# Decoder layer on one core: key norms of the first pair sent within SBUF, value copies of both halves moved behind the second half's norms

## Chip, cores, metric

One Trainium2 chip (trn2), one core. The metric is the device time of one execution in microseconds (us). The kernel before took 251.32 us, the median of 3 runs (251.21 to 253.81).

## What is computed

A decoder layer on x of 8 batches x 128 tokens x 128 features, in fp32: `x + attention(layernorm(x))`, then a cross attention with an exponential gate over a context (4 heads of 32), then a mixture of 8 experts of which each token takes 2. The change is in the preparation of the first part, the attention with 16 heads of 8:

```python
q, k, v = (proj(Wq), proj(Wk), proj(Wv))           # (x @ W.T) cut into 16 heads of 8
qn = sum(q * q, -1);  kn = sum(k * k, -1)          # norms of each query and key
diff_sq = max(qn[:, None] - 2 * q @ k.T + kn[None, :], 0)
ed = sqrt(diff_sq + 1e-8);  ns = qn[:, None] + kn[None, :]
dist = where(ed < .1, taylor(ed, ns), where(ed > 2, asymp(ed, ns), ed * sqrt(1 + c * ns)))
o = softmax(causal(-beta * dist)) @ v
...
x = x + o @ Wo.T
```

## The kernel before, in words

Every engine runs its own list of instructions in the order in which it is written, and waits on semaphores (`wait_ge`). There is no planner: a wait that is not met holds everything behind it on that engine.

**The preparation** works on two halves of 4 batches (the loop `for c in range(NCH)`, NCH = 2, on each engine). For each half:

- VectorE normalises the rows, TensorE transposes them, ScalarE puts the result in `xT`.
- TensorE multiplies by Wq and Wk into the PSUM tile `P1` (lines 1369 to 1371), then by Wv into `P3` (lines 1374 to 1378; 8 matmuls, which the trace lists as 16 records), then by a block matrix that sums the squares to norms, into `P2` (lines 1379 to 1382, 2 matmuls), then a quarter of the rows by Wv again into `PO` (lines 1383 to 1385, which raise `v_full`). All matmul records carry line 1353, that of the helper `mm`.
- ScalarE copies q and k out of `P1` as bf16 parts and as fp32, and squares them (lines 719 to 722), copies the norms twice out of `P2` (lines 731 and 732, `wn_done`) and then the values out of `P3` and `PO` into `vab`, in six copies (lines 738 to 742, which raise `v_done`).
- VectorE splits q, k and their norms into three bf16 parts each (lines 972 to 987). The last are the keys' norms in the tile `nsl`; line 987 raises `split_done`.

`P3` and `PO` have one buffer for both halves, so TensorE waits at line 1374 until ScalarE has copied the values of the first half (`v_done` at 1) before it writes those of the second.

**The stacks.** The scores of a batch are matmuls of stacked parts: `stq` (queries), `stk` (keys, with norms, for the distance) and `stn` (the norms, for ns). A stack is built by transfers over DRAM: SP stores the split parts of a pair of batches (`store_q` line 497, `store_kn` line 506: 4 transfers of q, one of k, one of the keys' norms) to `q_split`, `k_split` and `n_split`, and reads them back rearranged (`load_stack` line 407: per k of 2, two transfers each for `stq`, `stk` and `stn`, lines 416, 421, 427). Each of the six raises `stack_in[k]` by 16, and TensorE waits for 96. For the first pair (`first=True`) SP waits for the stores of q, of k and of the norms, each right before the reads that need it. The order on SP: store the first pair, load both its stacks, store the second pair (line 525), load, and so on; the third and fourth pair belong to the second half.

**The steps.** Behind the preparation, 16 units (one batch, half of the heads) run through a pipeline written out step by step. In step s TensorE makes the ns scores of unit s+1 (`scores(..., sn_, "n1_full")`) and the distance scores of unit s+2 into `P1` (`"d2_full"`, line 1424); ScalarE begins each step with a Relu of `P1` (line 760); VectorE and GpSimd do the selections. GpSimd's `spread` (line 627) copies values within `vab` in steps 0 and 2, after `v_done`. The cross attention of the first half is mixed into the last steps, then come the gates, the router and the experts.

Of the kernel before, what the change touches and what calls it, by code (L numbers as in the profile page):

```python
# [6 lines left out]
B, S, D = 8, 128, 128  # L7
NT = B * S
H, DH = 16, 8
XH, XD = 4, 32  # L10
E, F, FC = 8, 256, 2
CB = 4
NCH = B // CB
# [3 lines left out]
PT_ = PB * S  # L17
# [42 lines left out]
HALF = S // 2  # L60
# [105 lines left out]
def decoder_layer(nc, x, ctx, ctx_t, wq_t, wk_t, wv_t, wo_t, log_c, log_beta, gates_k, gates_b,  # L166
# [7 lines left out]
    with es:  # L174
        def sb(name, shape, dt=fp32):
            return es.enter_context(nc.sbuf_tensor(name, shape, dt))
# [9 lines left out]
        def sem(name):  # L186
            return es.enter_context(nc.semaphore(name))
# [16 lines left out]
        wq_sb, wk_sb, wv_sb, wo_sb = (sb(n, [128, 128]) for n in ("wq_sb", "wk_sb", "wv_sb", "wo_sb"))  # L204
# [24 lines left out]
        xT = sb("xT", [128, NT])  # L229
# [14 lines left out]
        nsl = sb("nsl", [128, NCH, CT], bf16)  # L244
        vab = sb("vab", [128, B, 2, 4, 72])

        sk_, sn_ = ([sb(f"{n}{k}", [128, 4 * PB, 2, S], bf16) for k in range(2)] for n in ("stk", "stn"))
# [62 lines left out]
        P3 = es.enter_context(nc.psum_tensor("P3", [128, 2, 512], fp32))  # L310
# [2 lines left out]


        names = ("cf_in par_in cb_in wqkv_in misc_in ctx_in exp_in stack0 out_done qsplit_done "
                 "q0_stored k0_stored n0_stored hn_done mv0_done mv1_done mv2_done r0_done xn_done tr_full xT_done v_full nrm_full qkf_done "
                 "sq_done v_done wn_done split_b split_c split_done low_done centred vmean_done gc_full coef_done init_done chain_a "
                 "chain_d chain_p d2_full n1_full e2_done l1_done sqn_done wt_done lp_done ds_done pT_done "
                 "shift_done oT_done ge_done da_done sel_done prod_done dist_done nm_done o_copied o_done "
# [6 lines left out]
        sm = {n: sem(n) for n in names}  # L326
        x_in = [sem(f"x_in{c}") for c in range(NCH)]
        stored = [sem(f"stored{p}") for p in range(NP)]
        stack_in = [sem(f"stack_in{k}") for k in range(2)]
# [37 lines left out]
        def wait(eng, name, n):  # L367

            if n is None or (isinstance(n, int) and n <= 0):
                return  # L370
            eng.wait_ge(sm[name], n)
# [28 lines left out]
        def tok(t, c, b=None):  # L400

            return t[:, c * CT:(c + 1) * CT] if b is None else t[:, c * CT + b * S:c * CT + (b + 1) * S]
# [4 lines left out]
        def load_stack(sp, bp, k, first=False):  # L407


            n = bass.ds(bp, 1)  # L410
            half = [slice(j * HALF, (j + 1) * HALF) for j in range(2)]
            if first:
                sp.wait_ge(sm["q0_stored"], 64)
            for j in range(2):
                q = q_dram[n, 2 * j + k].rearrange("a s d g t -> (a s d) (g t)")
                sp.dma_start(sq_[k][half[j], :, :].rearrange("p g t -> p (g t)"), q).then_inc(stack_in[k], 16)
            if first:
                sp.wait_ge(sm["k0_stored"], 16)
            for j in range(2):
                keys = k_dram[n, :, j, k].rearrange("a s d g (b t) -> (a s) d (g b) t", t=S)  # L420
                sp.dma_start(sk_[k][half[j], :, j, :], keys).then_inc(stack_in[k], 16)
            if first:
                sp.wait_ge(sm["n0_stored"], 16)
            for j in range(2):
                last = slice(j * HALF + HALF - DH, (j + 1) * HALF)
                norms = n_dram[n, j, k].rearrange("a d g (b t) -> (a d) (g b) t", t=S)
                sp.dma_start(sn_[k][last, :, j, :], norms).then_inc(stack_in[k], 16)
# [42 lines left out]
        def _(sp):  # L470
# [26 lines left out]
            def store_q(n, done):  # L497
                sp.wait_ge(sm["qsplit_done"], n // 2 + 1)
                sp.wait_ge(sm["low_done"], n // 2 * 2 + 2)
                cols = slice(n % 2 * PT_, (n % 2 + 1) * PT_)  # L500
                for jk in range(4):
                    rows = slice(jk * 32, (jk + 1) * 32)
                    sp.dma_start(q_dram[n, jk].rearrange("s d g t -> (d g) s t"),
                                 split[n // 2][rows, 0, :, cols]).then_inc(done, 16)

            def store_kn(n, k_done, n_done):
                sp.wait_ge(sm["split_done"], n // 2 + 1)
                cols = slice(n % 2 * PT_, (n % 2 + 1) * PT_)
                sp.dma_start(k_dram[n].rearrange("s j k d g t -> (j k d g) s t"),
                             split[n // 2][:, 1, :, cols]).then_inc(k_done, 16)  # L510
                sp.dma_start(n_dram[n].rearrange("j k d g t -> (j k d g) t"), nsl[:, n // 2, cols]).then_inc(n_done, 16)

            def next_stack(bp, k):
# [4 lines left out]


            store_q(0, sm["q0_stored"])  # L520
            store_kn(0, sm["k0_stored"], sm["n0_stored"])
            sp.wait_ge(sm["zeroed"], 1)
            for k in range(2):
                load_stack(sp, 0, k, first=True)
# [154 lines left out]
        def _(act):  # L679
# [32 lines left out]
            for c in range(NCH):  # L712
                wait(act, "split_b", 2 * c)
                wait(act, "nrm_full", 2 * c)
                for s in range(2):

                    act.wait_ge(sm["qk_full"], 2 * c + s + 1)
                    sign = 1.0 if s == 0 else -2.0
                    A(split[c][:, s, 0:3, :] if s == 0 else split[c][:, s, 1:6:2, :],  # L719
                      P1[:, s, :].unsqueeze(1).broadcast_to([128, 3, CT]), ACT.Copy, scale=sign)  # L720
                    A(qkf[:, s, :], P1[:, s, :], ACT.Copy, scale=sign).then_inc(sm["qkf_done"], 1)
                    A(qk_sq[:, s, :], P1[:, s, :], ACT.Square).then_inc(sm["sq_done"], 1)
                if c == 0:
                    evacuate_xT(NO[0, 1], PM[:, :], tok(xT, 1))

                act.wait_ge(sm["coef_done"], 1)
                wait(act, "split_done", c)
                for s in range(2):
                    act.wait_ge(sm["nrm_full"], 2 * c + s + 1)
                    bias = {} if s == 0 else {"bias": col(K_C)}  # L730
                    A(u0[:, s, :], P2[:, s, :], ACT.Identity, scale=coef[:, :], **bias)
                    A(wn[:, s, :], P2[:, s, :], ACT.Identity, scale=coef[:, :], **bias).then_inc(sm["wn_done"], 1)

                act.wait_ge(sm["v_full"], c + 1)
                act.wait_ge(sm["init_done"], 2)
                for k in range(2):
                    v4 = [vab[:, c * CB:(c + 1) * CB, k, n, :].rearrange("p b (h n) -> p b h n", n=DH + 1) for n in range(4)]
                    A(v4[0][:, :, :, 0:DH], P3[:, 0, :].rearrange("p (b k h n) -> p b k h n", b=CB, k=2, h=8)[:, :, k, :, :],
                      ACT.Copy)
                    A(v4[2][96:128, :, :, 0:DH],  # L740
                      PO[96:128, :].rearrange("p (b k h n) -> p b k h n", b=CB, k=2, h=8)[:, :, k, :, :], ACT.Copy)
                    last = A(v4[3][HALF:128, :, 1:8:2, 0:DH],
                             P3[HALF:128, 1, 0:256].rearrange("p (b k h n) -> p b k h n", b=CB, k=2, h=4)[:, :, k, :, :], ACT.Copy)
                last.then_inc(sm["v_done"], 1)
# [606 lines left out]
        def _(pe):  # L1351
            def mm(out_, lhsT, rhs, start=True, stop=True, **more):
                return nc.tensor.matmul(out_, lhsT, rhs, start=start, stop=stop, **more)  # L1353
# [7 lines left out]
            pe.wait_ge(sm["cf_in"], 16)  # L1361
            pe.wait_ge(sm["wqkv_in"], 48)
            others = wv_sb[:, :].rearrange("p (m q n) -> p m q n", m=8, q=2)[:, :, 1, :]
            for c in range(NCH):
                if c == 0:
                    transpose_rows(NO[0, 0], PM)
                pe.wait_ge(sm["xT_done"], NO[0, c] + 1)

                for s, w in enumerate((wq_sb, wk_sb)):
                    wait(pe, "sq_done", 2 * c)  # L1370
                    mm(P1[:, s, :], w[:, :], tok(xT, c)).then_inc(sm["qk_full"], 1)
                if c == 0:
                    transpose_rows(NO[0, 1], PM)
                wait(pe, "v_done", c)
                for b in range(CB):
                    mm(P3[:, 0, b * S:(b + 1) * S], tok(xT, c, b), wv_sb[:, :])
                for b in range(CB):
                    mm(P3[HALF:128, 1, b * 64:(b + 1) * 64], tok(xT, c, b)[:, 0:HALF], others)
                wait(pe, "wn_done", 2 * c)
                for s in range(2):  # L1380
                    pe.wait_ge(sm["sq_done"], 2 * c + s + 1)
                    mm(P2[:, s, :], headblk, qk_sq[:, s, :]).then_inc(sm["nrm_full"], 1)
                for b in range(CB):
                    last = mm(PO[96:128, b * S:(b + 1) * S], tok(xT, c, b)[:, 0:ST], wv_sb[:, :])
                last.then_inc(sm["v_full"], 1)
# [311 lines left out]
```

## Time and profile before

| | us |
|---|---|
| median of 3 runs | 251.32 |
| lowest, highest | 251.21, 253.81 |
| the profiled execution, whole | 252.72 |
| its span, first to last instruction | 250.9 |

All times of rows come from that one profiled execution and count from the start of its span; 1.8 us of its time lie outside the span. A row of a timeline gives the start, the duration, the engine, the line, the operation, the tile written and those read, how many instructions were merged, and in brackets how long the engine had been idle before and what ended that. "DMA stn<-n_split" is a transfer of `n_split` into `stn`; "SPq" is SP's queue while it issues one.

### The profile page before, as it was taken

Reading aid. Unit: us, or ns where it says so; the run is one execution under the profiler, and the core shown is the slowest. Engines: PE = TensorE matmul, PEld = TensorE weight load, DVE = VectorE, ACT = ScalarE, POOL = GpSimd, SP = SyncE. Lnnn points to the kernel's source line nnn. Section 1 sums busy time; section 2 is a strip of 40 time slices with the busy share of each in tenths; the row PEclk is TensorE's granted clock in tenths of the full one; section 3 lists DMA queues with packets and bytes.
Section 4 is the critical chain, followed back from the end, with each engine's and each line's share of the span. In section 5 each row is a group of like instructions: output and inputs, shape, how many; then the busy total and the mean of one; then the engine's idle time right before and its main releaser. Section 6 shows DMA issues by size and latency. Waiting matters only on the chain.

```text
span 250.9 us, 6400 instructions
## 1 busy us (share of the span) xinstructions
PE 196.4 (78%) x2340; PEld 149.9 (60%) x2341; DVE 190.2 (76%) x532; ACT 156.6 (62%) x319; POOL 112.0 (45%) x151
## 2 busy tenths in 40 slices
PE   0697342668586669687898886999999898999995
PEld 0353132456464457475566742588989787898884
DVE  5879879999999999977676489464877853656554
ACT  2399969999999998853464211764565558332320
POOL 9730344685664455626153036002467645744000
PEclk9999955575979785755599677999999999999999
DMA  4304675858394179100003100000000000100001
GB/s 118 95 2 116 158 167 152 213 145 203 92 311 135 36 200 322 41 3 0 4 3 121 48 1 0 3 0 0 0 3 1 1 3 0 42 1 3 0 3 43
DMA packets 28396, 17.49 MB, mean 70 GB/s; under 512 B 11588, under 2 KB 26444, under 8 KB 28108
## 3 DMA queue, kind: packets, MB, share of 16 engines
q1 hardware_dynamic: 28364, 17.08, 24.8%
q8 instruction: 19, 0.31, 0.5%
q14 instruction: 13, 0.11, 0.1%
HBM read 12.09 MB, written 4.98 MB: 68 GB/s over the span
## 4 chain that ended last, share of the span: by engine, by line
PE 45%; DVE 28%; issue 12%; ACT 9%; DMA 4%; SPq 1%; DVEq 1%; ACTq 0%
PE P L1353 30%; PE PO L1353 11%; DVE nm L1031 4%; DVE dist L1072 3%; PE PM L1353 3%; DVE dist_mem L1019 3%; DVE xn L952 2%; DVE dist_mem L1037 2%; DMA k_split<-split_mem 1%; DMA x_sb<-x 1%; DMA stn<-n_split 1%; ACT split_mem L719 1%; ACT dist_mem L796 1%; DVE dist_mem L1012 1%; DVE nm L1064 1%
## 5 line engine op out<-in xcount | busy, mean ns | idle before, releaser
L1314 DVE SCALAR_TENSOR_TENSOR dist_mem<-P,gub,dist_mem 128x512 f32<-128x512 f32 x32 | 23.8, 749 | 24.8 <-ACT dist_mem L874 24.5
L874 ACT ACTIVATE dist_mem<-P,gub 128x512 f32<-128x512 f32 x32 | 21.9, 687 | 30.9 <-PE P L1353 30.9
L608 POOL TENSOR_SCALAR m_gt<-dist_mem 128x640 uint8<-128x640 f32 x16 | 29.2, 1824 | 6.9 <-issue 5.0
L1353 PEld LDWEIGHTS PO<-proj_mem,dist_mem 128*128 128x128 f32 x244 | 29.4, 192 | 1.1 <-DVE ctx_sb L1332 0.2
L1353 PE MATMUL PO<-proj_mem,dist_mem 128*128 128x128 f32 x244 | 30.0, 276 | 0.0
L1353 PE MATMUL P<-xhi,whi 128*128 128x512 f32 x64 | 26.5, 415 | 1.1 <-DVE dist_mem L1314 1.1
L1353 PE MATMUL P<-cf,dist 128*128 128x128 f32 x80 | 22.0, 359 | 6.4 <-ACT shift L802 6.4
L597 POOL TENSOR_TENSOR dist<-dist,cf 128x128 f32<-128x128 f32 x16 | 7.3, 456 | 41.5 <-DVE dist L1072 41.5
L1353 PE MATMUL P<-xhi,wlo 128*128 128x512 f32 x64 | 25.0, 391 | 0.0
L1353 PE MATMUL P<-xlo,whi 128*128 128x512 f32 x64 | 25.0, 391 | 0.0
L658 POOL TENSOR_TENSOR wlo<-wgu,whi 128x512 fp32r<-128x512 f32 x16 | 20.4, 1273 | 3.2 <-POOL whi L655 3.2
L1353 PEld LDWEIGHTS P<-cf,dist 128*128 128x128 f32 x80 | 14.5, 181 | 11.8 <-ACT shift L802 9.4
L1353 PE MATMUL P<-stn,stq 128*32 128x256 bf16 (+3 forms) x256 | 10.7, 307 | 12.5 <-DVE dist_mem L1019 12.5
L655 POOL CAST whi<-wgu 128x512 fp32r<-128x512 f32 x16 | 10.3, 644 | 21.6 <-PE P L1353 21.6
L1353 PE MATMUL P<-shift,cb 128*128 128x128 bf16 x80 | 19.8, 267 | 0.0
L666 POOL TENSOR_TENSOR ctx_sb<-ctx_sb,dist_mem 128x512 f32<-128x512 f32 x8 | 10.4, 1298 | 17.8 <-ACT dist_mem L882 17.8
L1353 PEld LDWEIGHTS P<-stn,stq 128*32 128x32 bf16 x256 | 7.2, 120 | 16.7 <-issue 16.3
L1031 DVE TENSOR_REDUCE nm<-dist 128x2 f32<-128x256 f32 (+1 forms) x64 | 15.4, 303 | 0.8 <-POOL dist L600 0.7
L1353 PE MATMUL P<-stk,stq 128*32 128x256 bf16 (+3 forms) x256 | 10.6, 307 | 5.5 <-DMA stn<-n_split 3.6
L1012 DVE SCALAR_TENSOR_TENSOR dist_mem<-dist_mem,P 128x640 f32<-128x640 f32 x16 | 13.1, 819 | 2.0 <-ACT sqn L785 0.9
L791 ACT ACTIVATE lp<-dist_mem 128x640 f32<-128x640 f32 x16 | 11.8, 736 | 4.4 <-DVE dist_mem L1037 3.9
L1353 PE MATMUL PO<-vab,proj_mem 128*32 128x9 f32 (+1 forms) x896 | 13.4, 191 | 1.2 <-ACT proj_mem L774 1.1
(255 smaller groups left out, 522.1 us busy)
## 6 DMA issues: line engine op xcount, KB each, us to landing
q_split<-split_mem SPq DMA_DIRECT2D x16, 128.0 KB, 2.4
k_split<-split_mem SPq DMA_DIRECT2D x4, 512.0 KB, 3.9
stq<-q_split SPq DMA_DIRECT2D x16, 128.0 KB
stk<-k_split SPq DMA_DIRECT2D x16, 128.0 KB
split_mem<-no_rows SPq DMA_DIRECT2D x1, 1024.0 KB, 5.4
wgu<-gate_w SPq DMA_DIRECT2D x1, 1024.0 KB, 5.8
wgu<-up_w SPq DMA_DIRECT2D x1, 1024.0 KB, 10.0
dist<-no_rows SPq DMA_DIRECT2D x1, 1024.0 KB, 4.9
```

The costliest lines, as they stand in the source:

```text
L608: pool.tensor_scalar(m_gt[:, g.k % 2, :], e2[:, g.k % 2, :], 4.0 - ATT_EPS, None, ALU.is_gt).then_inc(sm["gt_done"], 1)
L655: pool.tensor_copy(hi, w).then_inc(sm["whi_done"], 1)
L658: pool.tensor_tensor(lo, w, hi, ALU.subtract).then_inc(sm["w_ready"], 1)
L666: pool.tensor_tensor(chunk(acc, 0), chunk(acc, 0), yw[:, :, :], ALU.add).then_inc(sm["added"], 1)
L791: A(lp[:, :], prod[:, s.k % 2, :], ACT.Ln, scale=16.0).then_inc(sm["lp_done"], 1)
L874: A(sil[:, f, :], (P1, P2)[f][:, 0, :], ACT.Silu, bias=gub[:, 0, one:one + 1]).then_inc(sm["sil_done"], 1)
L1012: V.scalar_tensor_tensor(da[:, p, :], l1[:, p, :], 2.0, P2f, ALU.mult, ALU.add).then_inc(sm["da_done"], 1)
L1019: V.copy_predicated(wt[:, p, :], m_ge[:, p, :], P2f).then_inc(sm["sel_done"], 1)
L1031: last = V.tensor_reduce(m[:, strip, :], strip_of(d, strip), AX.X, ALU.min, negate=True)
L1072: V.copy_predicated(dist[:, far.k % 4, :], m_gt[:, far.k % 2, :], da[:, far.k % 2, :]).then_inc(sm["dist_done"], 1)
L1314: V.scalar_tensor_tensor(hT[:, z % 2 * 2 + f, :], (P1, P2)[f][:, 1, :], gub[:, 1, one:one + 1], sil[:, f, :], ALU.add, ALU.mult).then_inc( ...
L1353: return nc.tensor.matmul(out_, lhsT, rhs, start=start, stop=stop, **more)
```

## The change

The first pair's norms of the keys are no longer stored to DRAM and read back: `load_stack` with `first=True` begins with two transfers from `nsl` straight into `stn` (both in SBUF), ahead of the wait for the stored queries, and returns before the reads of `n_split`. `store_kn(0)` leaves the norms' store out. The other pairs keep their way.

ScalarE's copies of the values move out of the loop over the halves into a second loop behind it, so it first does q, k and norms of both halves and then the values of both. TensorE keeps the first half's order; in the second half its value matmuls into `P3` come behind the two norm matmuls. Nothing else changes.

```diff
@@ load_stack
             if first:
+                for j in range(2):
+                    rows = slice((2 * j + k) * 32, (2 * j + k + 1) * 32)
+                    last = slice(j * HALF + HALF - DH, (j + 1) * HALF)
+                    sp.dma_start(sn_[k][last, :, j, :], nsl[rows, 0, 0:PT_].rearrange("p (b t) -> p b t", t=S)).then_inc(stack_in[k], 16)
                 sp.wait_ge(sm["q0_stored"], 64)
...
             if first:
-                sp.wait_ge(sm["n0_stored"], 16)
+                return
@@ store_kn
-            def store_kn(n, k_done, n_done):
+            def store_kn(n, k_done, n_done=None):
...
+                if n_done is None:
+                    return
                 sp.dma_start(n_dram[n].rearrange("j k d g t -> (j k d g) t"), nsl[:, n // 2, cols]).then_inc(n_done, 16)
...
-            store_kn(0, sm["k0_stored"], sm["n0_stored"])
+            store_kn(0, sm["k0_stored"])
@@ scalar, in the loop over the halves, behind the norms
+            for c in range(NCH):
                 act.wait_ge(sm["v_full"], c + 1)
                 act.wait_ge(sm["init_done"], 2)
                 for k in range(2):
@@ tensor
+            def values_in(c):
+                wait(pe, "v_done", c)
+                for b in range(CB):
+                    mm(P3[:, 0, b * S:(b + 1) * S], tok(xT, c, b), wv_sb[:, :])
+                for b in range(CB):
+                    mm(P3[HALF:128, 1, b * 64:(b + 1) * 64], tok(xT, c, b)[:, 0:HALF], others)
+
...
-                wait(pe, "v_done", c)
-                for b in range(CB):
-                    mm(P3[:, 0, b * S:(b + 1) * S], tok(xT, c, b), wv_sb[:, :])
-                for b in range(CB):
-                    mm(P3[HALF:128, 1, b * 64:(b + 1) * 64], tok(xT, c, b)[:, 0:HALF], others)
+                if c == 0:
+                    values_in(c)
                 wait(pe, "wn_done", 2 * c)
                 for s in range(2):
                     pe.wait_ge(sm["sq_done"], 2 * c + s + 1)
                     mm(P2[:, s, :], headblk, qk_sq[:, s, :]).then_inc(sm["nrm_full"], 1)
+                if c == 1:
+                    values_in(c)
```

## Rows read from the trace of the kernel before

**Rows 1.** The page, busy time of each engine, share of the span, instructions:

```profile
PE 196.4 (78%) x2340; PEld 149.9 (60%) x2341; DVE 190.2 (76%) x532; ACT 156.6 (62%) x319; POOL 112.0 (45%) x151
```

**Rows 2.** The chain of waits, 15 to 45 us: start, us, what:

```profile
23.01 0.36 DVE nsl L987
...
23.39 3.33 DMA k_split<-split_mem
...
28.11 0.94 SPq L427
...
29.09 2.80 DMA stn<-n_split
...
32.16 0.75 PE P L1353 x15
...
32.94 0.71 ACT dist_mem L760
```

**Rows 3.** SP's timeline, 0 to 60 us: start, us, instruction, tiles, count:

```profile
9.30 3.20 SPq L494 DMA_DIRECT2D stn<-stack_init  x4
...
23.82 0.64 SPq L511 DMA_DIRECT2D n_split<-nsl  x1
24.92 1.36 SPq L416 DMA_DIRECT2D stq<-q_split  x2
26.74 1.33 SPq L421 DMA_DIRECT2D stk<-k_split  x2
...
34.01 1.91 SPq L503 DMA_DIRECT2D q_split<-split_mem  x4
...
44.59 1.91 SPq L503 DMA_DIRECT2D q_split<-split_mem  x4
```

**Rows 4.** ScalarE's timeline, 0 to 75 us: start, us, instruction, idle before:

```profile
21.67 1.45 ACT L719 ACTIVATE split_mem<-P 128x1536 bf16<-128x1536 f32 x1
...
27.64 0.78 ACT L731 ACTIVATE wgu<-P,cf,coef 128x512 bf16<-128x512 f32 x1
...
28.98 0.38 ACT L738 ACTIVATE vab<-P 128x256 f32<-128x256 f32 x1
...
30.84 0.29 ACT L742 ACTIVATE vab<-P 64x128 f32<-64x128 f32 x1
32.94 0.70 ACT L760 ACTIVATE dist_mem<-P 128x640 f32<-128x640 f32 x1 [1.81 <-PE P L1353]
```

**Rows 5.** TensorE's timeline, 0 to 75 us, same columns:

```profile
9.76 2.07 PE L1353 MATMUL P<-xT,wq_sb 128*128 128x512 f32 x2 [0.69 <-ACT xT L705]
...
18.73 1.12 PE L1353 MATMUL P<-xT,wq_sb 128*128 128x512 f32 x2
...
21.70 1.77 PE L1353 MATMUL P<-wv_sb,xT 128*128 128x128 f32 x16 [0.99 <-ACT vab L742]
...
26.48 1.12 PE L1353 MATMUL P<-proj_mem,cf 128*128 128x512 f32 x2 [1.14 <-ACT proj_mem L722]
27.53 1.06 PE L1353 MATMUL PO<-wv_sb,xT 128*32 128x128 f32 x8
```

**Rows 6.** Stretches: engines' busy us (instructions), PEclk (granted TensorE clock), DMA share, GB/s:

```profile
28.60:30.90 2.30, 0.00 (x0) 0.00 (x0) 2.23 (x4) 2.24 (x7) 0.20 (x1) 1.00 0.54 122
31.00:32.10 1.10, 0.00 (x0) 0.00 (x0) 1.03 (x3) 0.13 (x1) 0.00 (x0) 0.50 0.75 168
...
47.70:51.40 3.70, 3.67 (x98) 3.00 (x98) 3.70 (x9) 3.67 (x6) 3.56 (x6) 0.50 0.90 246
51.50:54.80 3.30, 1.48 (x21) 1.02 (x19) 3.17 (x7) 3.20 (x7) 3.22 (x7) 1.00 0.44 102
42.80:75.00 32.20, 21.72 (x563) 16.93 (x567) 31.65 (x80) 31.62 (x55) 21.70 (x32) 0.71 0.71 188
106.00:126.40 20.40, 17.09 (x206) 12.52 (x206) 14.63 (x49) 9.23 (x19) 7.20 (x12) 0.50 0.01 2
```

**Rows 7.** The chain of waits of 100 to 130 us, share by line:

```profile
by line: PE P L1353 35.6%; issue 11.9%; DVE dist_mem L1019 8.7%; PE PO L1353 5.8%; DVE nm L1031 5.8%; DVE dist_mem L1037 5.4%; DVE xn L952 4.5%; PE PM L1353 3.3%; ACT split_mem L835 3.0%; ACT dist_mem L796 2.5%; DVE split_mem L1131 2.3%; AC
```

More of the change, by code:

```diff
@@ L315, in decoder_layer @@
         names = ("cf_in par_in cb_in wqkv_in misc_in ctx_in exp_in stack0 out_done qsplit_done "
-                 "q0_stored k0_stored n0_stored hn_done mv0_done mv1_done mv2_done r0_done xn_done tr_full xT_done v_full nrm_full qkf_done "
+                 "q0_stored k0_stored hn_done mv0_done mv1_done mv2_done r0_done xn_done tr_full xT_done v_full nrm_full qkf_done "
                  "sq_done v_done wn_done split_b split_c split_done low_done centred vmean_done gc_full coef_done init_done chain_a "
```

## The prediction

> **What bounds the kernel now.** The page first: no engine fills the span; TensorE shows 78% and VectorE 76% [rows 1], shares averaged over stages with different limits. The change sits in the first 35 us, so the next view is the chain of waits of that stretch [rows 2]. It leads from VectorE's last norm of the first half (L987, until 23.37) over the store of the keys (23.39, 3.33 us), SP's issues up to L427, and the second transfer of the norms into `stn` (issued by 29.09, 2.80 us) to TensorE's first scores at 32.16 and ScalarE's first Relu at 32.94. That Relu is the start line of the steps: whatever moves it moves all behind it, as from 42.8 to 75 us VectorE is busy for 31.65 and ScalarE for 31.62 of 32.2 us [rows 6], so a late start cannot be made up there.
>
> Third, ScalarE's and TensorE's own timelines [rows 4, 5], because the chain names only the last of several conditions. ScalarE ends its last copy of values at 30.84 + 0.29 = 31.13 and then idles 1.81 us until the scores are there. So the transfers have a lead of only 1.81 us over ScalarE as the bound of the Relu; ScalarE is the next to be late.
>
> **Part 1, the norms within SBUF.** On SP it takes away one issue of 0.64 us (`n_split`, 23.82) [rows 3] and moves two issues of norms per k from behind the keys' reads to ahead of the queries' reads. The pair of reads into `stn` ends at 29.09 + about 0.7 [rows 2, 3]; an issue from SBUF to SBUF is not in the trace, the nearest rows are 0.64 (`n_split`) and 0.80 each (L494, four in 3.20) [rows 3]. I take 1.6 for the pair, with 1.3 and 1.7 as ends. Then, after the keys' store is issued until 23.8: norms until 25.4; the queries' two reads, 1.36, until 26.8; the keys' store landed at 26.72, so the keys' two reads, 1.33, run without a pause until 28.1, the second of them given to the queue at about 27.5. With 2.80 us to landing, as the norms' last read took, the first stack is complete at 30.3 instead of 29.09 + 2.80 = 31.89: 1.6 us earlier. The stack of k = 1 and the second pair's stores (34.01 now) come 1.6 us earlier too; nothing waits for them at that time.
>
> By themselves these 1.6 us would move the scores to 30.6 and, as they need 0.75 us and ScalarE is free at 31.13, the Relu from 32.94 to about 31.4: a gain of 1.5 us. What gives it is the order of issue on SP, not the saved trip over DRAM: L427 begins at 28.11, straight behind the keys' reads (26.74 + 1.33 = 28.07) [rows 2, 3], so the norms' store had landed by then and SP did not wait for it. The Trainium skill (DMA: Bandwidth & Descriptors, Anatomy of one DMA) puts most of a transfer's fixed cost of some 2 us into the receipt of the write, heaviest in DRAM; by that the trip saved would be worth about 2 us. The trace doesn't agree that this is on the path here: the store's receipt is hidden behind 3.6 us of other issues on SP.
>
> **Part 2, the copies of the values.** ScalarE's work is the same, in another order: the six copies of the first half leave the place before 21.67, and both halves' copies now stand behind the second half's norms. The second half's q copy then starts when its matmuls end, 18.73 + 1.12 = 19.85, say 19.89 instead of 21.67 [rows 4, 5]: 1.78 us earlier. The links behind it (copies, squares, norm matmuls, copies of the norms) wait only for each other, so all shift by 1.78, and the place where the copies of values begin moves from 28.98 to 27.20. What needs the earlier second half? Its stores are the third pair's, behind the second pair's loads on SP at 44.59 [rows 3]. So the 1.78 us earned there are worth nothing.
>
> The price comes next. At 27.20 ScalarE copies the first half's values: six copies, 31.13 - 28.98 = 2.15 us, until 29.35. Only then is `v_done` at 1, and only then may TensorE overwrite `P3`. So the second half's value matmuls cannot run ahead of these copies any more. Before, they ran at 21.70, released by the same `v_done` (idle 0.99 <- ACT vab) [rows 5], while ScalarE had seven us of other work. Now ScalarE has nothing: its next instructions in order are the second half's value copies, which wait for `v_full`. It stands through the whole round trip: 8 value matmuls and 4 into `PO`, then six copies; and the first Relu is queued behind them. TensorE's scores are queued behind the same matmuls, so the stack that is complete at 30.3 finds TensorE busy, and part 1's gain is hidden.
>
> The round trip: at the full clock 1.77 + 1.06 = 2.83 us [rows 5]. At the half clock the same kind of matmul (128x512 fp32, x2) took 2.07 as the first work of the kernel against 1.12 later [rows 5]; these 1.85 times, near the ratio 2 of the clock's two levels, make 5.24. Which it is hangs on the clock. After TensorE's last matmul before the scores (27.53 + 1.06 = 28.59) the granted clock was still 1.00 up to 30.9 and 0.50 (1.2 of 2.4 GHz) from 31.0 on [rows 6], with 3.57 us idle in all. After the change TensorE ends the k norms at 26.48 + 1.12 - 1.78 = 25.82 and idles until 29.40, as long a pause, and it idled more before it. So I expect the fall before or as the values start. When the clock rose again, TensorE had been busy without a gap from 47.7 to 51.4 [rows 6]. If it rises after as long a stretch of value matmuls, 3.7 us at half the speed do 2.0 of the 2.83, the rest runs at full: 4.5 us. Between 4.5 and 5.24 I take 4.8. The Trainium skill (TensorE: Matmul & The Clock Gate, What's actually happening) calls the slow clock the default, released only by recent activity, and the trace agrees: 0.50 after 3.57 us of idling. By its rule the round trip starts slow, which is the case taken.
>
> Sum: 29.40 + 4.8 = 34.2; six copies, 2.15: 36.35; the Relu at 36.35 instead of 32.94: **+3.4 us**. With the full clock 29.40 + 2.83 + 2.15 = 34.4: +1.5. With the half clock throughout 36.8: +3.9. Nothing behind the Relu changes its order; `spread` waits for `v_done` at 1 (29.35) and 2 (36.35), both ahead of steps 0 and 2.
>
> The profiled execution, 252.72, would become 256.1. It lies 1.4 us over the median of the runs, and I put the shift on the median: 251.32 + 3.4 = **254.7**.
>
> **Rivals.**
> (a) The round trip at the full clock: +1.5, 252.8. For it: the clock stayed at 1.00 through 2.3 us of idling. Against: it fell within the third us, and this pause is 3.6.
> (b) ScalarE's order costs nothing and part 1 shows: the Relu at 31.4, 249.8. It decides at whether the second half's values are in PSUM by 31.4 - 2.15 = 29.2, when the first half's copies end at 29.35 and share the one `P3`. The code leaves no way that I see.
> (c) The other side: a later start falls differently on TensorE's clock further on. From 106 to 126.4 us the clock was 0.50 with TensorE busy 17.09 of 20.4 us [rows 6], and TensorE is 35.6 + 5.8 + 3.3 = 44.7% of the chain there [rows 7], 9.1 us. If this stretch ran at the full clock, some 4.6 us would go: 251.32 + 3.4 - 4.6 = 250.1, not slower than before. It decides at whether the clock's fall before 106 stays out. For it: runs of one kernel differ by 2.6 us. Against: nothing in the change shortens TensorE's pauses there, which the steps set.
> (d) The same the other way: a stretch of that kind more at the half clock, +4.6: 259.3.
>
> **How the numbers follow.** Forecast 0.64, (a) 0.18, (b) 0.05, (c) 0.07, (d) 0.06. About 1% (2.5 us) is what a measurement of this kernel can tell from no change. The forecast's own range, +2.9 to +3.9 and half a us or so of scatter on either side, is 253.7 to 255.8; it ends now and then below 253.8, so 0.55 of its 0.64 count as slower, and with (d) 0.61. Within 1%: (a), the rest of the forecast, and most of (b) and (c): 0.35. Faster: 0.04. The range goes down to (a) and up past the half clock with some of (d): 252.3 to 256.9.
>
> **What would show it.** Right: ScalarE's q copy of the second half near 19.9; its value copies in one block from 27.2, broken by an idle of 3 to 5 us with TensorE as releaser; value matmuls at 29.4, longer than 1.77 us; the first stack no longer in the chain of waits; the Relu between 34.4 and 36.8; the distance from the Relu to the end as before. On SP, the reads of the queries begin at 25.4 and the second pair's stores at 32.4. Wrong: a Relu before 33, value matmuls that start before 29, a step rate that changes, or a transfer of norms that lands last.

## The result, and the profile after

The changed kernel took 254.44 us in the median of 6 runs (253.80 to 259.49) beside 251.48 for the kernel before in the same job (6 runs, 250.79 to 253.81): a ratio of 1.0103, 95% interval 1.0068 to 1.0138, or 2.96 us more by the medians where +3.4 and 254.7 were forecast. Here and below the ratio leaves out runs in a slower state, such as that of 259.49 us. The profiled execution took 254.26 us with a span of 252.4, against 252.72 and 250.9.

The chain of waits of the changed kernel, 15 to 50 us (start, us, what), beside [rows 2]:

```profile
29.14 0.30 ACT vab L749
...
29.48 3.12 PE P L1360 x16
32.60 1.19 PE PO L1360 x5
...
34.20 0.38 ACT vab L745
...
36.37 0.71 ACT dist_mem L767
```

The DMAs have left the chain. In their place stands ScalarE's last copy of the first half's values, then TensorE's value matmuls, which wait for that copy, then ScalarE's copies of the second half, and then the Relu, L760 before and L767 now, at 36.37 instead of 32.94: 3.43 us later.

ScalarE's timeline of the changed kernel, beside [rows 4]:

```profile
19.97 1.45 ACT L725 ACTIVATE split_mem<-P 128x1536 bf16<-128x1536 f32 x1 [0.38 <-PE P L1360]
...
27.27 0.38 ACT L745 ACTIVATE vab<-P 128x256 f32<-128x256 f32 x1
...
34.20 0.38 ACT L745 ACTIVATE vab<-P 128x256 f32<-128x256 f32 x1 [4.78 <-PE PO L1360]
...
36.37 0.70 ACT L767 ACTIVATE dist_mem<-P 128x640 f32<-128x640 f32 x1
```

The q copy of the second half starts at 19.97 instead of 21.67, the copies of values at 27.27. The third row is the price: 4.78 us of idling, ended by TensorE's matmuls into `PO`.

TensorE's timeline of the changed kernel, beside [rows 5]:

```profile
22.54 1.10 PE L1360 MATMUL P<-proj_mem,cf 128*128 128x512 f32 x2 [1.83 <-ACT proj_mem L728]
24.77 1.12 PE L1360 MATMUL P<-proj_mem,cf 128*128 128x512 f32 x2 [1.14 <-ACT proj_mem L728]
29.48 3.12 PE L1360 MATMUL P<-wv_sb,xT 128*128 128x128 f32 x16 [3.58 <-ACT vab L749]
32.53 1.28 PE L1360 MATMUL PO<-wv_sb,xT 128*32 128x128 f32 x5
```

The value matmuls wait 3.58 us for ScalarE and then take 3.12 us, where they took 1.77 [rows 5]. The granted clock says why. Stretches of the changed kernel, columns as in [rows 6]:

```profile
25.80:27.40 1.60, 0.10 (x1) 0.00 (x0) 1.60 (x2) 1.52 (x4) 0.97 (x2) 0.85 0.57 158
27.50:29.30 1.80, 0.00 (x0) 0.00 (x0) 1.73 (x3) 1.74 (x6) 1.03 (x1) 0.50 0.40 108
29.40:30.90 1.50, 1.42 (x6) 1.43 (x7) 1.43 (x4) 0.02 (x1) 0.00 (x0) 0.50 0.63 142
...
33.00:34.00 1.00, 1.00 (x20) 0.89 (x18) 0.00 (x0) 0.00 (x0) 0.00 (x0) 0.63 0.51 115
```

TensorE had been idle since 25.9; the clock fell before 27.5, was at 0.50 (1.2 GHz) when the values began, and rose between 33 and 34 us, after some 4 us of unbroken matmuls. It fell earlier than in the kernel before, where it was still at 1.00 after 2.3 us of idling [rows 6]. On SP the first pair's order is the forecast one, and 0.2 to 0.4 us later than reckoned:

```profile
23.82 1.74 SPq L416 DMA_DIRECT2D stn<-nsl  x2
25.61 1.18 SPq L420 DMA_DIRECT2D stq<-q_split  x2
27.03 1.27 SPq L425 DMA_DIRECT2D stk<-k_split  x2
...
32.76 2.34 SPq L507 DMA_DIRECT2D q_split<-split_mem  x4
```

**What became of the 3.43 us.** VectorE's write of `dist` (L1072 before, L1079 after) comes once per unit. Two of them before, and the same two after:

```profile
110.51 0.86 DVE L1072 COPY_PREDICATED dist<-m_gt,dist_mem 128x640 f32<-128x640 uint8 x1
...
120.93 0.88 DVE L1072 COPY_PREDICATED dist<-m_gt,dist_mem 128x640 f32<-128x640 uint8 x1
```

```profile
114.00 0.88 DVE L1079 COPY_PREDICATED dist<-m_gt,dist_mem 128x640 f32<-128x640 uint8 x1
...
123.02 0.88 DVE L1079 COPY_PREDICATED dist<-m_gt,dist_mem 128x640 f32<-128x640 uint8 x1
```

The lag is 3.49 and then 2.09 us; at the first experts' Silu it is 1.51. Up to the fourteenth unit the delay is carried along one to one. From 110 us on some is given back, and the clock is what differs there: both kernels from 110 to 114 us and from the first to the second of these writes, the kernel before in the first fence:

```profile
110.00:114.00 4.00, 3.64 (x70) 3.43 (x71) 2.43 (x11) 1.59 (x4) 2.46 (x4) 0.50 0.00 0
110.51:120.93 10.42, 8.12 (x140) 6.54 (x139) 7.57 (x26) 3.59 (x10) 5.24 (x8) 0.50 0.01 2
```

```profile
110.00:114.00 4.00, 2.78 (x40) 2.42 (x37) 4.00 (x13) 3.81 (x8) 0.45 (x1) 1.00 0.02 4
114.00:123.02 9.02, 6.36 (x136) 4.83 (x135) 7.63 (x27) 3.61 (x10) 5.24 (x8) 0.59 0.01 2
```

The stretch between the two writes took 10.42 us before and 9.02 after, so 1.40 us were given back there. How much is given back differs between executions: the two profiled ones differ by 1.54 us, the medians by 2.96.

### The profile page after: what moved, and what is told of

It reads as the page before. It is cut to its first block, busy times and chain, and to the rows that moved or that the text cites. A ratio compares the mean times of both kernels' runs of the same rounds, so it can differ in the third digit from the quotient of the medians.

```text
span 252.4 us, 6399 instructions
## 1 busy us (share of the span) xinstructions
PE 192.7 (76%) x2341; PEld 148.0 (59%) x2341; DVE 190.2 (75%) x532; ACT 156.1 (62%) x319; POOL 112.8 (45%) x151
## 4 chain that ended last, share of the span: by engine, by line
PE 46%; DVE 27%; issue 14%; ACT 11%; DMA 1%; DVEq 1%; ACTq 0%
PE P L1360 30%; PE PO L1360 12%; DVE nm L1038 4%; PE PM L1360 3%; DVE dist L1079 3%; DVE dist_mem L1026 3%; DVE xn L959 2%; DMA x_sb<-x 1%; ACT split_mem L725 1%; DVE dist_mem L1044 1%; DVE nm L1071 1%; DVE nm L1054 1%; DVE dist_mem L1019 1%; DVE split_mem L1138 1%; ACT dist_mem L767 1%
## 5 line engine op out<-in xcount | busy, mean ns | idle before, releaser
L1360 PEld LDWEIGHTS PO<-proj_mem,dist_mem 128*128 128x128 f32 x244 | 29.4, 192 | 1.2 <-DVE ctx_sb L1339 0.2
L1360 PE MATMUL P<-cf,dist 128*128 128x128 f32 x80 | 20.8, 344 | 6.7 <-ACT shift L809 6.7
L1360 PEld LDWEIGHTS P<-cf,dist 128*128 128x128 f32 x80 | 13.7, 172 | 11.6 <-ACT shift L809 9.6
L1360 PE MATMUL P<-stn,stq 128*32 128x64 bf16 (+3 forms) x256 | 10.0, 290 | 13.5 <-DVE dist_mem L1026 13.5
L1360 PE MATMUL P<-shift,cb 128*128 128x128 bf16 x80 | 18.7, 257 | 0.0
L1360 PEld LDWEIGHTS PO<-vab,proj_mem 128*32 128x32 f32 x896 | 12.1, 129 | 5.2 <-issue 3.9
```

## The experiments

Shifts of the Relu and of later marks are against the profiled execution of the kernel before (32.94); ratios are against the kernel before in the same job, of 17 to 29 runs.

**norms_only**: the change without its edits on ScalarE and TensorE.

```diff
-            for c in range(NCH):
                 act.wait_ge(sm["v_full"], c + 1)
...
-                if c == 0:
-                    values_in(c)
+                values_in(c)
                 wait(pe, "wn_done", 2 * c)
...
-                if c == 1:
-                    values_in(c)
```

> Part 1 alone: the first pair's norms by transfers within SBUF, the values copied and multiplied where they were before. Theory (ScalarE's round trip hides part 1): the Relu that starts the steps at about 31.4 us instead of 32.94, so 1.5 us less than the kernel before, near 249.9. Rival (the transfers were hidden anyway, or the SBUF transfers land last): Relu at 32.9, no change.

Measured: ratio 0.9959 (0.9928 to 0.9990), and the Relu at 32.19, 0.75 earlier. The direction is the theory's, the size is half of it. TensorE's and SP's timelines of this run:

```profile
31.68 0.46 PE L1359 MATMUL P<-stk,stq 128*32 128x256 bf16 x16 [2.38 <-DMA stk<-k_split]
```

```profile
27.03 1.27 SPq L425 DMA_DIRECT2D stk<-k_split  x2
```

The first scores still wait, now for the keys: their reads were issued by 28.30, and the scores began at 31.68. With 0.27 us between landing and scores, as in the kernel before (31.89 to 32.16 [rows 2]), the stack was complete at about 31.4, or 0.5 us earlier, not 1.6. Of the 0.75 us, 0.48 are the earlier start of the scores (31.68 for 32.16) and 0.27 that they ran at the full clock (0.51 us from their start to the Relu, for 0.78). Neither is clearly part 1's. The clock is not, and the start varies as much without part 1: in the profile of delay (below), whose norms go over DRAM, the first scores began at 31.63:

```profile
31.63 0.46 PE L1355 MATMUL P<-stk,stq 128*32 128x256 bf16 x16 [1.42 <-DMA stn<-n_split]
```

So the ratio shows a small gain, and the profiles do not show where it comes from. Behind the scores stands VectorE, in the chain of waits of the same run:

```profile
33.95 0.26 DVE nsl L993
34.21 0.10 DVE m_ge L1065
```

It finishes the second half's splits at 34.21 and only then begins the first step, where it waited for the Relu before. This costs little: its next instruction (L1018) begins at 34.54, where 0.75 us ahead of its time in the kernel before (35.11, L1012 there) would be 34.36.

**norms_last**: as norms_only, with the two transfers behind the keys' reads.

```diff
             if first:
-                for j in range(2):
-                    ...
-                    sp.dma_start(sn_[k][last, :, j, :], nsl[rows, 0, 0:PT_]...)
                 sp.wait_ge(sm["q0_stored"], 64)
...
             if first:
+                for j in range(2):
+                    ...
+                    sp.dma_start(sn_[k][last, :, j, :], nsl[rows, 0, 0:PT_]...)
                 return
```

> Part 1 alone with the two norm transfers within SBUF issued last, behind the keys' reads, where the reads from DRAM stood. Theory (the gain of part 1 is the order of issue on SP, the saved trip over DRAM was hidden): Relu at 32.9 as before, no change, 251.5. Rival (the saved trip over DRAM is what counts): Relu near 31.4, 1.5 us less.

Measured: ratio 0.9975 (0.9938 to 1.0012), not told apart from no change; the Relu at 32.70. The first scores:

```profile
32.19 0.46 PE L1359 MATMUL P<-stk,stq 128*32 128x256 bf16 x16 [2.69 <-DMA stn<-nsl]
```

They wait for `stn` again, at 32.19 as at 32.16 before. No gain of the saved trip over DRAM shows, as the theory said. But the order of issue, which the theory credited with 1.5 us, gave no more than the 0.5 us between 31.68 and 32.19, and by the 31.63 of delay this is no more than executions differ.

**stack_alone**: as norms_only, with the second stack held back until the first scores are done.

```diff
             for k in range(2):
+                if k == 1:
+                    sp.wait_ge(sm["d2_full"], 1)
                 load_stack(sp, 0, k, first=True)
```

> As norms_only, but the second stack (k = 1) is issued only when the first scores are done, so nothing is queued behind the first stack's reads of the keys. In norms_only those reads landed at 31.65, 3.35 us after the last was issued, and not at 30.3 as the prediction had it. Theory A (the reads of the keys are slow by themselves): first scores still wait until about 31.6. Theory B (the transfers issued behind them share the DMA engines and hold them up): first scores by 30.8. In both cases the second stack comes some 2 us later than before and may hold up the third unit.

Measured: ratio 1.0071 (1.0028 to 1.0113). TensorE's timeline:

```profile
31.90 0.46 PE L1361 MATMUL P<-stk,stq 128*32 128x256 bf16 x16 [2.55 <-DMA stk<-k_split]
...
39.72 0.72 PE L1361 MATMUL P<-stk,stq 128*32 128x256 bf16 x16 [2.49 <-issue]
```

Theory A: with nothing queued behind the reads of the keys, issued by 28.34 here, the scores still began at 31.90. The record of packets between 28.5 and 30.7 us shows what fills most of that time:

```profile
DMA packets 1022, 0.26 MB, mean 118 GB/s; under 512 B 1020, under 2 KB 1020, under 8 KB 1022
```

The 0.26 MB are the two reads (128 KB each), cut into some 1020 small packets, at less than half of the 246 GB/s seen elsewhere [rows 6]. The third unit's scores then stood for 2.49 us; the reads of the second stack's keys were issued until 36.38 in this run, and 3.3 us later these scores begin, at 39.72. The loss begins with that late stack.

**values_only**: part 2 alone, the norms over DRAM as before.

```diff
+            for c in range(NCH):
                 act.wait_ge(sm["v_full"], c + 1)
...
-                wait(pe, "v_done", c)
-                ...
+                if c == 0:
+                    values_in(c)
                 wait(pe, "wn_done", 2 * c)
                 ...
+                if c == 1:
+                    values_in(c)
```

> Part 2 alone: the copies of the values behind the second half's norms, the norms over DRAM as before. Theory (the whole loss is part 2, and part 1 is hidden behind it): Relu at about 36.4 as in the changed kernel, some 3 us more than before, near 254.4. Rival (part 1 still saves something in the changed kernel, or costs something on SP): a time and a Relu that differ from the changed kernel's by over 0.5 us.

Measured: ratio 1.0144 (1.0083 to 1.0204), 255.58 us; the Relu at 37.69. The loss is part 2's. The Relu is 1.3 us later than in the changed kernel, which looks like the rival, but TensorE's timeline shows where that comes from:

```profile
22.86 1.10 PE L1354 MATMUL P<-proj_mem,cf 128*128 128x512 f32 x2 [1.83 <-ACT proj_mem L722]
25.09 2.08 PE L1354 MATMUL P<-proj_mem,cf 128*128 128x512 f32 x2 [1.14 <-ACT proj_mem L722]
30.75 3.12 PE L1354 MATMUL P<-wv_sb,xT 128*128 128x128 f32 x16 [3.58 <-ACT vab L743]
```

The wait for ScalarE (3.58) and the value matmuls (3.12) are those of the changed kernel. The norms of the keys took 2.08 us instead of 1.12, and the stage began 0.32 us later (22.86 for 22.54): 0.96 + 0.32 make the 1.3. Here the clock had fallen already ahead of these norms, in the gap of 1.14 us, which was there before the change too [rows 5], behind one of 1.83 us, which the new order leaves.

**again**: the changed kernel once more, unchanged.

> The changed kernel once more, for a second profile. Theory (the changed order leaves TensorE gaps of 1.8 and 1.1 us ahead of the keys' norms, and in some executions the clock falls there already): the Relu either at 36.4 with the norm matmuls of k at 1.1 us, or at about 37.4 with them at 2.1 us; the value round trip 4.7 to 4.8 us in both. Rival: another Relu, or a shorter round trip.

One execution, 256.39 us, with the Relu at 37.99. Its norms of the keys show the same 2.08, its value matmuls the same 3.12, after a start 0.52 us later than in the first profile:

```profile
25.29 2.08 PE L1360 MATMUL P<-proj_mem,cf 128*128 128x512 f32 x2 [1.14 <-ACT proj_mem L728]
30.95 3.12 PE L1360 MATMUL P<-wv_sb,xT 128*128 128x128 f32 x16 [3.58 <-ACT vab L749]
```

So the Relu is 3.4 us late in one execution of the changed kernel and 5.05 in another, 0.96 of the difference for norms at the half clock.

**warm**: the changed kernel, TensorE kept busy in the long pause. The added products are not used.

```diff
                 if c == 1:
+                    pe.wait_ge(sm["cb_in"], 16)
+                    for _ in range(14):
+                        mm(PM[:, :], ident_b, cb[:, 0:512])
                     values_in(c)
```

> The changed kernel with 14 added bf16 matmuls of 128x512 into the idle bank PM between the second half's norms and its values, where TensorE idled for 3.6 us; their result is not used. Theory (the round trip is long because TensorE's clock fell in that pause): the granted clock stays 1.00, the value matmuls and those into PO take 2.8 us instead of 4.7, the Relu comes at about 34.5, 1.9 us less than in the changed kernel, near 252.6. Rival (the round trip is bound by something else, such as loading the weights or the waits): Relu at 36.4 as in the changed kernel.

Measured: ratio 1.0099 (1.0067 to 1.0130), 254.21 us, no gain that shows beside the changed kernel's 1.0103; the Relu at 35.80, 0.57 earlier than in the changed kernel's profile. TensorE's and ScalarE's timelines:

```profile
25.17 2.07 PE L1360 MATMUL P<-proj_mem,cf 128*128 128x512 f32 x2 [1.14 <-ACT proj_mem L728]
...
30.83 1.77 PE L1360 MATMUL P<-wv_sb,xT 128*128 128x128 f32 x16
```

```profile
33.62 0.39 ACT L745 ACTIVATE vab<-P 128x256 f32<-128x256 f32 x1 [2.85 <-PE PO L1360]
...
35.80 0.70 ACT L767 ACTIVATE dist_mem<-P 128x640 f32<-128x640 f32 x1
```

The theory of the round trip holds: the value matmuls took 1.77 us again, and ScalarE idled 2.85 instead of 4.78, 1.93 less, as reckoned. But in this execution too the norms of the keys ran at 2.07, 0.95 lost, and the stage began 0.40 later: 1.93 - 0.95 - 0.40 = 0.58. The forecast of the time, 252.6, missed: what the low clock in the round trip costs is shown in the profile and not in the medians.

**other_banks**: the changed kernel with the second half's values in other PSUM banks.

```diff
             def values_in(c):
-                wait(pe, "v_done", c)
+                main, odd = (P3[:, 0, :], P3[:, 1, :]) if c == 0 else (PM, P2[:, 0, :])
                 for b in range(CB):
-                    mm(P3[:, 0, b * S:(b + 1) * S], tok(xT, c, b), wv_sb[:, :])
+                    mm(main[:, b * S:(b + 1) * S], tok(xT, c, b), wv_sb[:, :])
+                wait(pe, "wn_done", 4 * c)
                 ...
```

(The matmuls into `PO` go to `P2[:, 1, :]` for the second half, ScalarE copies from there, and the first ns scores wait for `v_done` at 2.)

> The changed kernel, but the second half's values go to PSUM banks that are free at that time (PM and P2), so that TensorE need not wait for the first half's copies. Theory (the single P3 makes the round trip): ScalarE's twelve copies follow without a pause, the 4.78 us of idling are gone, the Relu comes at about 31.5 and the time is some 1.4 us below the kernel before, near 250.0. Rival (the order on ScalarE itself costs, whatever the banks): still slower than before, over 253.

Measured: ratio 0.9976 (0.9945 to 1.0007); the Relu at 32.62. ScalarE's timeline, from the last copy of the first half on:

```profile
30.13 0.29 ACT L750 ACTIVATE vab<-P 64x128 f32<-64x128 f32 x1
30.44 0.39 ACT L746 ACTIVATE vab<-PM 128x256 f32<-128x256 f32 x1
...
32.62 0.70 ACT L768 ACTIVATE dist_mem<-P 128x640 f32<-128x640 f32 x1
```

The twelve copies follow without a pause. Against the changed kernel the Relu is 3.75 us earlier and the time about 1.3% lower, with the same order on ScalarE: the single `P3` is what makes the new order slow. Beside the kernel before no gain is told apart. The Relu is not at 31.5, as the norms of the keys took 2.08 us here too:

```profile
24.81 2.08 PE L1361 MATMUL P<-proj_mem,cf 128*128 128x512 f32 x2 [1.14 <-ACT proj_mem L728]
```

**banks_early**: the same, with the four main value matmuls in the gap behind q and k.

```diff
                 if c == 0:
                     values_in(c)
+                else:
+                    for b in range(CB):
+                        mm(PM[:, b * S:(b + 1) * S], tok(xT, c, b), wv_sb[:, :])
                 wait(pe, "wn_done", 2 * c)
```

> As other_banks, but the second half's four main value matmuls run right behind its q and k matmuls into the free bank PM, in the gap that the changed order leaves on TensorE. Theory (in the run of other_banks the norms of the keys ran at the half clock, 2.08 us instead of 1.12, because that gap let the clock fall): the granted clock stays at 1.00 up to 27 us, the norm matmuls of k take 1.1 us, ScalarE's twelve copies end at about 31.6 instead of 32.6, the first scores wait for the keys' stack until about 31.8, the Relu comes at 32.2 to 32.5, the time 0.5 us below the kernel before. Rival (the clock falls whatever fills the gap): Relu at 32.6 or later.

Measured: ratio 1.0011 (0.9968 to 1.0054). Half of the theory held:

```profile
24.77 1.13 PE L1361 MATMUL P<-proj_mem,cf 128*128 128x512 f32 x2 [1.14 <-ACT proj_mem L728]
27.43 2.96 PE L1361 MATMUL P<-wv_sb,xT 128*64 128x64 f32 x16 [1.54 <-ACT proj_mem L738]
31.73 0.46 PE L1361 MATMUL P<-stk,stq 128*32 128x256 bf16 x16 [1.33 <-DMA stk<-k_split]
```

The norms of the keys are back at 1.13 us, but the clock fell behind them, the remaining value matmuls took 2.96 us instead of the 1.67 they took in other_banks, and ScalarE's copies ended at 32.6 again. Had they not, the scores would have been the bound: they started at 31.73, waiting for `stk`.

**delay and delay6**: the kernel before with eight and six unused copies on ScalarE ahead of the steps.

```diff
+            for _ in range(8):
+                link(A(sqn[:, 0:512], x_sb[:, 0:4, :].rearrange("p b d -> p (b d)"), ACT.Copy))
             steps(step, -1, NU + 4)
```

> The kernel before with eight added copies on ScalarE, linked one to the next and not used, ahead of the steps: nothing but a later Relu, at about 36.4. Theory (the changed kernel's loss is the later Relu alone, part of which is given back where TensorE's clock falls otherwise from 100 us on): the same time as the changed kernel within 1 us, near 254.4, with the steps late by 3.4 up to 100 us. Rival (the changed kernel loses or gains elsewhere too): a time that differs by over 1 us at the same Relu.

> As delay, with six added copies instead of eight: the Relu at about 36.1, 3.1 us late. In the profile of delay TensorE stood for 4.13 us in the middle of the scores of the fifth unit, which the trace puts to issue. Theory (a later Relu alone makes the changed kernel's loss, and the stall at the fifth unit was a mishap of that run): 2.5 to 3.1 us more than before, near 254.4, and no such stall. Rival (a later start without the earlier transfers of the changed kernel brings the stall each time): over 256.

delay: ratio 1.0207 (1.0155 to 1.0259), with the Relu at 37.72, 1.3 later than planned, most of it as the norms of the keys took 2.04 us here; so the loss, 5.2 us by the ratio, goes with a Relu 4.78 late and not with one 3.4 late. TensorE also stopped in the fifth unit's scores:

```profile
49.95 0.75 PE L1355 MATMUL P<-stk,stq 128*32 128x256 bf16 x15
54.83 0.23 PE L1355 MATMUL P<-stk,stq 128*32 128x64 bf16 x1 [4.13 <-issue]
```

delay6: ratio 1.0119 (1.0083 to 1.0156), 254.48 us, the changed kernel's loss within the error. But its theory expected no such stall, and its profile has it too, at the same place and of the same length:

```profile
53.51 0.23 PE L1355 MATMUL P<-stk,stq 128*32 128x64 bf16 x1 [4.13 <-issue]
```

From the first to the fourth write of `dist` the steps fall a further 1.7 us behind the kernel before in both (from 4.79 to 6.47 us in delay, from 3.47 to 5.17 in delay6). A late Relu alone does not bring this: it is 4.75 us late in values_only and 5.05 in again, and over the same stretch their steps stay as late as that. So these two kernels do more than start late, and their agreement with the changed kernel does not show that the later Relu alone makes its loss. What ended the stall the profiles do not tell. The better evidence is the changed kernel's own lag, carried along up to the fourteenth unit.

## Why the prediction was right, and where it was not

**Right, by its own steps.** The round trip on the one `P3`: ScalarE's idling was to be 3 to 5 us with TensorE as releaser, and was 4.78; the value matmuls were to start at 29.4 and at the half clock, and started at 29.48 and took 3.12 us; the round trip was to take 4.8 us and took 4.7 (29.48 to 34.17); the Relu was to come at 36.35 and came at 36.37. other_banks removes the single buffer and with it the loss; warm removes the low clock and with it 1.93 us of the idling; values_only has the whole loss without part 1. The steps carried the delay along one to one up to the fourteenth unit. The median rose by 2.96 us for a forecast of 3.4. The factor of 1.85 for the half clock was taken from a row for which no granted clock was shown; again bears it out, 2.08 us for 1.12 at a clock of 0.50 (25.29 to 27.40 us).

**Luck.** That the Relu agrees to 0.02 us is luck in part: in again, the same kernel, it came at 37.99. Two things that the forecast did not count pull against each other, the clock ahead of the norms and the 1.4 us that some executions give back in the last steps; both follow.

**Mis-sized: part 1.** The step was "with 2.80 us to landing, as the norms' last read took, the first stack is complete at 30.3". From the end of the issue of the keys' reads to the scores it takes 3.4 to 3.6 us (28.30 to 31.68 in norms_only, 28.34 to 31.90 in stack_alone). In the terms of the step: the second of them was given to the queue at 27.69 in norms_only and landed at about 31.4, after 3.7 us instead of 2.80. So the keys were nearly as late as the norms all along, and taking the norms off the end uncovers them. The price of a small transfer (16 KB into `stn`) had been put on a large one (128 KB into `stk`). Instead of 1.5 us part 1 alone is worth 0.41% (0.10 to 0.72%), about 1.0 us; whether an earlier stack makes it is not shown, as the kernels with the norms over DRAM begin their first scores at 31.63 (delay) and at 32.16.

**Too short: "the 1.78 us earned there are worth nothing".** The sentence looked only at SP's stores. In norms_only VectorE, with the second half's splits until 34.21, is the bound of the first step; in the order of the change it ends them at 31.82 + 0.35 = 32.17. But it held up the step by only 0.2 us there, and that execution was late anyway (ScalarE's q copy of the second half at 22.37, for 21.67 [rows 4]). The earlier second half has a use only once scores and Relu come earlier than VectorE, and the round trip takes that away.

**Missed: the clock ahead of the norms.** The forecast let the clock fall in the long pause only. Of the five profiles with the gaps unfilled (the changed kernel twice, values_only, warm, other_banks) four show the norms of the keys at 2.07 to 2.08 us; of the seven with values in the first gap two show 2.04 and 2.05 (delay and delay6). That adds 0.96 us in such an execution. Up to there delay and delay6 run as the kernel before, so the fall is not the new order's alone; that it is more frequent with the new order is likely, and with so few profiles not shown.

**Rival (c)** happened in part: 1.9 of the 3.43 us were given back in the profiled execution, between 110 us and the experts, where the clock was higher than before. The medians keep 2.96 us. The other profiles agree: from the fourteenth to the fifteenth write of `dist` it takes 10.41 to 10.43 us in the eight whose clock is 0.50 throughout (before, norms_only, norms_last, stack_alone, warm, other_banks, banks_early, delay6) and 9.02 to 9.12 us in the four with a mean of 0.58 or 0.59 (the changed kernel, again, values_only, delay). All four have a Relu that is 3.4 us or more late, but so has delay6. No run was made to steer the clock there, so that it is the cause is argued, not shown.

Of all versions norms_only has the lowest ratio, and its interval lies below that of the changed kernel and below 1; it overlaps with those of norms_last and other_banks.

## What to carry to other kernels

Before copies out of PSUM are moved behind later work, look at who waits to refill that bank: with one buffer the producer's next round moves behind the copies too, and if nothing else is queued on the copying engine, it stands through the whole round trip. If the transfer that ends last is taken away, the next one is read from its own size and its own landing; a wait on one count names only the last of six. Work that is moved behind a pause of TensorE may meet the low clock there: the value matmuls took 3.12 us instead of 1.77. And before a shift of half a microsecond between two profiles is given a cause, look how far the same row moves between executions in which nothing ahead of it differs.

## What the runs showed of the hardware

- Short gaps were enough for the clock to fall: with matmuls of 1.1 us between gaps of 1.83 and 1.14 us, the next matmuls took 2.07 to 2.08 us in four of five profiles and 1.12 in one, another execution of the changed kernel. The Trainium skill (TensorE: Matmul & The Clock Gate, What's actually happening) says that the activity window runs freely and does not start with the kernel; that the same code met either level agrees with it.
- The scores that wait for the reads of the keys began 3.38 us after the end of their issue with four more transfers issued behind them (norms_only) and 3.56 us after it with none (stack_alone), so what is issued later on the same queue did not hold them up here.
- The same stretch of work between two writes of `dist` took 10.42 us at a granted clock of 0.50 and 9.02 us at a mean of 0.59.
